# Moving half of the value projection behind the context rows, and four smaller reorderings, in a fused attention and routed feed-forward kernel

**Trace summary.** One profiled execution on the slowest core, in us unless ns is written; L12 is line 12 of the kernel. 1 busy time (PEld: TensorE's weight loads), 2 busy tenths in 40 slices (PEclk: granted clock), 3 DMA queues, 4 the chain that ended last, 5 costly groups with the idle time before them and its releaser, 6 DMA issues.

```text
span 2340.7 us, 54857 instructions
## 1 busy us (share of the span) xinstructions
PE 2265.2 (97%) x15488; PEld 1829.7 (78%) x15489; DVE 1676.0 (72%) x4896; ACT 1203.1 (51%) x2204; POOL 1418.7 (61%) x2357
## 2 busy tenths in 40 slices
PE   7799999999999999999999999999999999997997
PEld 6577788887888878788887788878788887776775
DVE  5877777777777777777777777777777777744664
ACT  2455554545555555554545555555554545544654
POOL 3456665556665566665556665566665556652766
PEclk7899999999999999999999999999999999998999
DMA  6334455445444444455455534444455445433552
GB/s 171 56 79 98 93 106 109 103 106 109 106 88 96 95 95 95 93 107 109 103 106 109 106 88 96 95 95 95 93 106 109 103 106 109 97 70 129 191 186 96
DMA packets 153805, 246.03 MB, mean 105 GB/s; under 512 B 36258, under 2 KB 96034, under 8 KB 153762
## 3 DMA queue, kind: packets, MB, share of 16 engines
q1 hardware_dynamic: 141092, 211.96, 42.8%
q0 software_dynamic: 12672, 33.58, 4.1%
HBM read 58.76 MB, written 52.43 MB: 48 GB/s over the span
## 4 chain that ended last, share of the span: by engine, by line
PE 83%; DVE 5%; issue 5%; ACT 3%; POOL 2%; DMA 1%; SPq 1%; DVEq 0%; POOLq 0%; ACTq 0%
PE ffn_bank L1329 23%; PE ffn_bank L1481 17%; PE score_bank L1432 9%; PE score_bank L1498 8%; PE mix_bank L1517 8%; PE mix_bank L1329 4%; PE score_bank L1329 3%; PE score_bank L1362 2%; PE ffn_bank L1689 2%; ACT probs L736 1%; PE mix_bank L1441 1%; PE score_bank L1689 1%; DVE cn_l L991 1%; PE mix_bank L1388 1%; DVE nT_l L991 1%
## 5 line engine op out<-in xcount | busy, mean ns | idle before, releaser
L736 ACT ACTIVATE probs<-score_bank 128x512 f32<-128x512 f32 (+1 forms) x1024 | 480.1, 555 | 183.0 <-PE score_bank L1498 182.9
L612 POOL TENSOR_SCALAR_AFFINE_SELECT probs<-probs 128x256 f32<-128x256 f32 x1280 | 567.3, 485 | 10.3 <-ACT probs L736 10.1
L1481 PE MATMUL ffn_bank<-w,hidden 128*128 128x256 f32 x2048 | 501.3, 381 | 0.0
L1481 PEld LDWEIGHTS ffn_bank<-w,hidden 128*128 128x128 f32 x2048 | 365.4, 190 | 39.9
L1088 DVE TENSOR_REDUCE row_max<-score_bank 128x2 f32<-128x256 f32 x1024 | 381.9, 414 | 0.0
L1081 DVE COPY_PREDICATED score_bank<-wraps_half,score_bank 128x128 f32<-128x128 uint32 x1024 | 250.3, 290 | 141.8 <-PE score_bank L1432 135.7
L721 ACT ACTIVATE hidden<-ffn_bank,b_col 128x512 f32<-128x512 f32 x256 | 176.2, 688 | 324.5 <-PE ffn_bank L1329 324.5
L1025 DVE COPY_PREDICATED probs<-wraps,v_ones 128x256 f32<-128x256 uint32 x512 | 284.0, 619 | 80.0 <-ACT probs L736 79.6
L1432 PE MATMUL score_bank<-k_stack,q_pad 96*128 96x192 f32 (+2 forms) x2048 | 322.7, 288 | 13.7 <-DVE row_max L1088 10.4
L1432 PEld LDWEIGHTS score_bank<-k_stack,q_pad 96*128 96x128 f32 x2048 | 297.5, 196 | 45.0 <-DVE row_max L1088 8.5
L1498 PE MATMUL score_bank<-q_pad,k_stack 98*128 98x512 f32 (+1 forms) x1024 | 317.8, 411 | 0.7 <-ACT probs L736 0.5
(11 more groups left out here) (200 smaller groups left out, 4010.2 us busy)
## 6 DMA issues: line engine op xcount, KB each, us to landing
q_pad<-q_h SPq DMA_DIRECT2D x512, 128.0 KB, 2.4
k_stack<-k_h SPq DMA_DIRECT2D x512, 64.0 KB, 2.0
q_pad<-q_l SPq DMA_DIRECT2D x256, 128.0 KB, 2.4
attended<-shape_constants SPq DMA_DIRECT2D x32, 544.0 KB, 10.1
x_in<-in_L_attn_x SPq DMA_DIRECT2D x32, 512.0 KB
k_stack<-k_l SPq DMA_DIRECT2D x256, 64.0 KB, 2.0
hidden<-attended SPq DMA_DIRECT2D x18, 512.0 KB, 4.0
ctxT<-attended SPq DMA_DIRECT2D x8, 512.0 KB, 4.1
```

Of the source, the lines that this page charges most:

```text
L612: done = nc.gpsimd.affine_select(out=block[:, s], in_=block[:, s], compare_op=ALU.is_ge, fill=0.0, base=0 if sign == 1 else WINDOW - P, pa ...
L736: nc.scalar.activation(probs[:, p % 4, 4 * P * kc:4 * P * kc + n], score_bank[kc][:, 0:n], ACT.Exp, scale=SCALE).then_inc(exp_done, 1)
L1481: last = mm(bank[:, D * (t % 2):D * (t % 2) + D], hidden[:, m, P * t:P * t + P], w2[:, m, :], start=m == 0, stop=m == NM - 1)
```

**Starting point.**

- median of 3 runs: 2343.99 us (2343.24 to 2345.04)
- the profiled execution: 2342.44 us, span in the profile 2340.7 us
- mean granted TensorE clock: 0.983 of full speed
- busy share of the span: PE 97%, weight loads 78%, DVE 72%, ACT 51%, POOL 61%
- chain of work that ended last: PE 83%, DVE 5%, issue 5%, ACT 3%, POOL 2%
- period of one iteration in the loop: 63.85 us (the same block starts at 1002.25 and 1066.10)

**Reference program.**

```python
x = x + attn_block(layernorm(x))
x = x + expert(layernorm(x))

def attn_block(x):
    h = layer_norm(x, ln1_w, ln1_b)
    q, k, v = h @ Wq + bq, h @ Wk + bk, h @ Wv + bv          # 16 heads of 16
    scores = einsum(q, k) * scale + bias                      # j <= i and i - j <= 128
    ctx = softmax(scores) @ v
    x = x + ctx @ Wo + bo
    h2 = layer_norm(x, ln2_w, ln2_b)
    return x + gelu(h2 @ W1 + b1) @ W2 + b2

def expert(x):                                                # W: 8 x 256 x 256
    idx = argmax(position_code(512, 32) @ sign(tile_sigs).T)  # one of 8 for each position
    return x @ W[idx].T + b[idx]
```

**Change tried.** In the iteration: `project_v(b + 1, 0)` leaves its place between the third and the fourth group of the context and is done in the next iteration behind `context_to_rows`. The output projection does the high terms of all four row tiles first, and the low terms behind them. The third quarter of `down` stays where it was and each later quarter moves one place on, the last one to between the two halves of `scores_T(b, 3)`, behind the first input transposes. In the setup: the hidden bias is finished in two halves, the prefix sums over the row tiles are made on VectorE so that three products replace fourteen, the routing of the experts is spread over the first four pairs, and the two loads of ln2 follow the first loads. In the second stage: the four expert numbers of a unit are loaded to registers together.

```diff
         def _(sp):
-            for i, v in enumerate((ln1_w, ln1_b, ln2_w, ln2_b)):
+            for i, v in enumerate((ln1_w, ln1_b)):
                 sp.dma_start(ln_col[:, i, :], col(v, KD), allow_slow_non_contiguous=True).then_inc(first_loaded, 16)
...
             sp.dma_start(cst, consts).then_inc(loaded, 16)
+            for i, v in enumerate((ln2_w, ln2_b)):
+                sp.dma_start(ln_col[:, 2 + i, :], col(v, KD), allow_slow_non_contiguous=True).then_inc(loaded, 16)
...
             def route_choice():
-                nc.vector.tensor_tensor(r_onehot, r_cand, spread(r_small[:, 1, :]), ALU.is_equal).then_inc(route_dve, 1)
+                link(nc.vector.tensor_tensor(r_onehot, r_cand, spread(r_small[:, 1, :]), ALU.is_equal))
+                nc.vector.memset(r_cand[:, 0, :], 0.0)
+                link(nc.vector.tensor_copy(r_cand[:, 1, :], r_onehot[:, 0, :]))
+                link(nc.vector.tensor_tensor(r_cand[:, 2, :], r_cand[:, 1, :], r_onehot[:, 1, :], ALU.add))
+                link(nc.vector.tensor_tensor(r_cand[:, 3, :], r_cand[:, 2, :], r_onehot[:, 2, :], ALU.add))
+                nc.vector.tensor_tensor(r_groups, r_cand[:, 3, :], r_onehot[:, 3, :], ALU.add).then_inc(route_dve, 1)
+                dve.wait_ge(route_dve, 1)
...
             def last_masks(b, p):
-                if isinstance(b, int) and b == 0 and p > 0:
-                    route_expert(p)
+                if isinstance(b, int) and b == 0 and 1 <= p <= NE // 2:
+                    for e in range(2 * p - 1, min(2 * p + 1, NE)):
+                        route_expert(e)
...
             def route_ranks():
                 pe.wait_ge(route_dve, 1)
-                for c in range(NT):
-                    for c2 in range(c + 1):
-                        mm(ffn_bank[0][:, NE * c:NE * c + NE], const("before") if c2 == c else const("ones"),
-                           r_onehot[:, c2, :], start=c2 == 0, stop=c2 == c)
-                for c in range(NT):
-                    last = mm(ffn_bank[0][:, NE * NT:NE * NT + NE], const("ones"), r_onehot[:, c, :], start=c == 0,
-                              stop=c == NT - 1)
-                last.then_inc(route_mm, 1)
+                ranks = ffn_bank[0][:, 0:NE * NT]
+                mm(ranks, const("before"), r_onehot.rearrange("p c e -> p (c e)"), start=True, stop=False)
+                mm(ranks, const("ones"), r_cand.rearrange("p c e -> p (c e)"), start=False, stop=True)
+                mm(ffn_bank[0][:, NE * NT:NE * NT + NE], const("ones"), r_groups, start=True, stop=True).then_inc(route_mm, 1)
...
-            def project_out(c, u):
+            def project_out(c):
                 until(pe, cTh_done, c, KD)
-                for s in range(2):
-                    cols = slice(P * (2 * u + s), P * (2 * u + s) + P)
-                    last = split_product(score_bank[2 + u][:, D * s:D * s + D], [
-                        (cn_h[:, k, cols], cn_l[:, k, cols], wo_h[:, k, :], wo_l[:, k, :]) for k in range(KD)],
-                        rows=True, low=lambda: until(pe, cTl_done, c, KD))
-                last.then_inc(attn_ready, 1)
+                for low in range(2):
+                    if low:
+                        until(pe, cTl_done, c, KD)
+                    for t in range(NT):
+                        out_t = score_bank[2 + t // 2][:, D * (t % 2):D * (t % 2) + D]
+                        cols = slice(P * t, P * t + P)
+                        terms = [(cn_l[:, k, cols], wo_h[:, k, :]) for k in range(KD)] if low else \
+                            [(cn_h[:, k, cols], w[:, k, :]) for w in (wo_h, wo_l) for k in range(KD)]
+                        for i, (lhsT, rhs) in enumerate(terms):
+                            last = mm(out_t, lhsT, rhs, start=not low and i == 0 and t % 2 == 0,
+                                      stop=bool(low) and i == KD - 1 and t % 2 == 1,
+                                      skip_group_check=True)
+                        if low and t % 2:
+                            last.then_inc(attn_ready, 1)
...
             def iteration(b, c, d, ahead):
                 if b is not None and c is not None:
+                    project_v(b, 0)
                     project_v(b, 1)
                 if b is not None:
                     project_qk(b, 1, 1)
...
                 if c is not None:
-                    project_out(c, 0)
-                    project_out(c, 1)
+                    project_out(c)
...
-                    if c is None and m == 1:
-                        hidden_bias(1)
...
                 if c is not None:
-                    for i in range(2, 4):
-                        down(c, i // 4, i % 4)
+                    down(c, 0, 2)
                 if c is None:
                     route_rows()
                 if b is not None:
                     scores_T(b, 0, (0, 1))
                     if c is not None:
-                        down(c, 1, 0)
+                        down(c, 0, 3)
                     scores_T(b, 0, (2, 3))
                     max_transposes(b, 1)
+                    if c is None:
+                        hidden_bias(1)
+                    if c is not None:
+                        down(c, 1, 0)
+                    scores_T(b, 1)
                     if c is not None:
                         down(c, 1, 1)
-                    scores_T(b, 1)
+                    scores_T(b, 2)
                     if c is not None:
                         down(c, 1, 2)
-                    scores_T(b, 2)
-                    if c is not None:
-                        down(c, 1, 3)
                     if ahead:
                         input_transposes(b + 1, c, (0,))
                     scores_T(b, 3, (0, 1))
+                    if c is not None:
+                        down(c, 1, 3)
                     context(b, 0, 0)
                     scores_T(b, 3, (2, 3))
...
                     if ahead:
                         project_qk(b + 1, 0, 1)
-                        project_v(b + 1, 0)
                     context(b, 3, 0)
                     context(b, 3, 1)
...
             def unit_products(n, i):
+                _, experts = nc.values_load_multi_w_load_instructions(
+                    unit_expert[0:1, bass.ds(n * RUN, RUN)], engines=[mybir.EngineType.PE], min_val=0, max_val=NE - 1)
...
                 for j in range(RUN):
-                    e = pe.value_load(unit_expert[0:1, bass.ds(n * RUN + j, 1)], min_val=0, max_val=NE - 1)
+                    e = experts[j]
```

More of the change, by code:

```diff
@@ L201, in build @@
         b1_mm = sem("b1_mm")
+        b1_done = sem("b1_done")
         route_mm = sem("route_mm")
@@ L364, in col @@
             return v.rearrange("(m p) -> p m", p=P)
-        NFIRST, NLOAD = 12, 8
+        NFIRST, NLOAD = 10, 10
         x_rows = x.rearrange("b (t p) d -> b p t d", p=P)
@@ L916, in output_bias, with hidden_bias @@
                 nc.vector.tensor_tensor(bo_row[:, :], mix_bank[0][:, 0:D], bo_row[:, :], ALU.add).then_inc(bo_done, 1)
-            def hidden_bias():
-                dve.wait_ge(b1_mm, 2)
-                link(nc.vector.tensor_tensor(b1_col[:, :], mix_bank[1][:, 0:NM], b1_col[:, :], ALU.add))
+            def hidden_bias(part):
+                dve.wait_ge(b1_mm, part + 1)
+                cols = slice(NM // 2 * part, NM // 2 * (part + 1))
+                nc.vector.tensor_tensor(b1_col[:, cols], (mix_bank, ffn_bank)[part][1][:, cols], b1_col[:, cols], ALU.add)\
+                    .then_inc(b1_done, 1)
             def route_choice():
@@ L1161, in iteration @@
                             if c is None:
-                                hidden_bias()
+                                hidden_bias(0)
                         if ahead and STATS_FROM <= h < STATS_FROM + NT:
@@ L1285, in hidden_bias @@
                     for k in range(KD):
-                        last = mm(mix_bank[1][:, m:m + 1], w1_raw[:, k, P * m:P * m + P], ln_col[:, 3, k:k + 1],
+                        last = mm((mix_bank, ffn_bank)[part][1][:, m:m + 1], w1_raw[:, k, P * m:P * m + P], ln_col[:, 3, k:k + 1],
                                   start=k == 0, stop=k == KD - 1)
@@ L1355, in input_transposes @@
                         until(pe, qkl_done, 0, 6)
+                        pe.wait_ge(b1_done, 2)
                 transpose_rows(normed, input_bank, nT_ready, ks)
@@ L1649, in iteration @@
                 else:
-                    for i in range(4, 8):
+                    for i in range(3, 8):
                         down(c, i // 4, i % 4)
```

**Outcome.** New time over old: 1.0351, so slower.

The changed kernel takes 2425.49 us (median of 5, 2423.64 to 2430.7), the kernel before 2343.99 us on the same chip: a ratio of 1.0351, 95% interval 1.0337 to 1.0365. That is 81.5 us more, where 36 us more was forecast, and outside the range. The profile of the changed kernel has a span of 2422.7 us at a mean granted clock of 0.983, the same as before: the clock isn't the cause.

What follows compares the result with a forecast made beforehand. The prediction took TensorE as the bound: 1.2 + 0.35 + 0.2 - 0.25 = 1.5 us an iteration, 31 times, 46 us; less 6 us for register loads and 4 us for setup, 2344 + 46 - 10 = 2380 us, range 2352 to 2398.

Steps and rivals of the forecast that it cites:

- the low terms of the output projection: Output projection, low terms last: removes a hold of about 0.25 us; 0.2 given back because the second normalisation comes later.
- the moved down blocks: Down block: down(c, 1, 3) ends about 1 us later, so the wait for nT_l grows by about 0.35 us.
- the register load: Second stage: one register load a unit cuts the weight loads' idle time on issue, mostly hidden; 6 us off.
- The new wait: At context_transposes: ScalarE needs 4.1 us to its second value copy, TensorE fills 2.9 us; a wait of 1.2 us.
- the loop's sum: Iteration: 1.2 + 0.35 + 0.2 - 0.25 = 1.5 us more, 31 times, 46 us.
- The setup's 4 us: Ahead of the loop: two small loads and eleven small products fewer, less five small VectorE operations; 4 us off.
- The way to the other side: At context_transposes: ScalarE's copies catch up, no new wait appears, about 2325 us; chance of a faster kernel 0.12.

**Why the prediction was wrong.**

The direction and the main mechanism held, the size did not: 81.5 us more instead of 36. The main cause of the outcome is ScalarE's fixed order of copies. The first half of the values was moved to behind the context rows, but ScalarE still copied it ahead of the four q copies, so its second value copy, for which TensorE's context transposes wait, came late. That is 1.37 of the 2.68 us by which each of the 31 iterations grew; moving the q copies ahead on ScalarE alone took 31 us off the changed kernel (42 by the period of its ordinary iteration; six others were lengthened by something else), and putting the block back 39 us. What the prediction missed is in the smaller terms: of some 46 us, the low terms of the output projection make 18, the moved down blocks 12, the register load 10 and the wait itself 5.

- The new wait was forecast at 1.2 us by adding ScalarE's copies (0.6 + 2.8 + 0.6) and latency against TensorE's 2.9 us of work. It measured 1.20 as a wait and 1.37 from start to start. Nearly right.
- The output projection's low terms, moved behind all high terms, were to save 0.25 us and give back 0.2. They saved 0.36 and gave back 0.90. This is the step that failed most. Behind the projection stands a chain over three engines, VectorE, GpSimd and then TensorE's second transposes, which begins half by half: before, the residual sum of the first half started while TensorE was still at the second. With all low terms at the end the first half is handed over 0.53 us later, counted from the start of the projection (VectorE's first sum starts 2.78 us in, before 2.25), while TensorE arrives 0.36 us sooner. 0.53 + 0.36 is the 0.9 us that the second transposes are longer. With the projection in two halves again the period fell by 0.51 us; the kernel's time, 2409 to 2448 us in single executions, settles nothing by itself, since up to 11 iterations of it were lengthened by something else.
- The moved blocks of the second feed-forward product were to cost 0.35 us, at the wait for the low part of the next rows. That place grew by 0.33, but the first transposed scores, which now come 4 products sooner, wait for VectorE's last row maxima too, and the stretch from there to the last scores is 0.42 us longer. That was left out of the sum. With the blocks back the period fell by 0.69 us and the time by 22.6 us.
- So the loop's sum was 1.5 us, where 2.68 was measured: 46 us against 83. With all three moves undone the kernel took 2343.25 us at the old period of 63.85.
- One register load a unit was to save 6 us. It costs 4.4: 2343.25 us with it, 2338.85 without, all else equal. The step that failed was to price idle weight loads, 16.0 us at one pair of banks, as if a joint load would only remove them. The blocks do run faster, typically 4.05 instead of 4.5 us for a unit, 12.6 us in all. But in 16 of 34 units the joint load leaves a gap of some 0.9 us ahead of the first block, which single loads never leave, and 16.6 us are lost between the start of the transposes and the first block. Most of the gaps stand in units whose transposes were already late, by up to 0.3 us; why the load isn't hidden there was not tested.
- The setup's 4 us were right: with everything but the setup and routing work as before the kernel takes 2338.85 us against 2342.95, ratio 0.9983 (0.9974 to 0.9993). Its second stage begins 3.6 us sooner (2139.28 against 2142.93). Which part of the setup gave this was not told apart.
- The way to the other side, that ScalarE would catch up, didn't open: it idled 5.70 us in front of the first value copy, with the q bank full, and could use none of it, and then had 3.8 us of copies in a row.

**What to carry to other kernels.**

When a block is moved on one engine, write down beside it the program order of the engines that empty its bank: an in-order engine that waits for the moved block holds up everything behind that wait, so its own order has to move too. When a wait of 0.3 us is removed by sending all the late operands to the end, ask what the consumer did with the first half in the meantime; a chain that works half by half is paced by the first hand-over. And read a loop change from its period and from start-to-start distances at the same places, as many holds are drawn inside a product's duration and appear in no list of waits.

**What the runs showed of the hardware.**

VectorE's masking of 128x256 values, 0.65 us in the usual case and at most 0.79 in the kernels before and changed, took about 2.6 us in 25 iterations of three of the experiments, each with the down blocks at their late place, while GpSimd ran selects over the same tensor without a gap (20 in 7.80 us, 0.39 each). The Trainium skill's page "SBUF — State Buffer", section "Who interferes with whom", says that a VectorE instruction with two SBUF inputs contends with a GpSimd instruction that reads SBUF. These are such instructions, and the trace agrees in kind: in an ordinary iteration two selects beside a pair of masks took 0.59 us instead of 0.42, so both sides lost a little; beside the mask of 2.58 us the selects kept to 0.41 to 0.46 us, and VectorE bore it all. The extra 1.9 us is about five selects' time. In the kernel before, 507 of the 512 masks had selects beside them and none was long, so such overlap alone doesn't do it. No run here took the selects away: neither the cause of the long masks nor what sets them off is shown.

After such a wait the granted clock of TensorE could fall: in the iteration shown to 0.50, the 1.2 GHz level, from 738 to 743 us, with 1.44 us and then 1.06 us of idling in the 4 us ahead of it; that iteration took 5 us more instead of 2. The clock fell like this in 13 of the 25 long iterations, 9 of them in the execution of 2447.96 us. The other 12 had the same two waits, 1.4 and 1.06 us, and kept the full clock, so what decides it stays open. Waits of 1.2 us alone, 31 times in the changed kernel, left the clock at full speed.
